# Moving the PSUM evictions of projection units behind the softmax evictions in a 16-head attention loop

## The diff under test

In `quad_of_16`, ScalarE's high part of the units finished in place 0 goes from ahead of the copy of head 1's transposed probabilities and the exponentials of head 1 of the next quad to behind both. On VectorE the low part of these units goes from ahead of the scores of head 2, the copy of head 2's probabilities and the reciprocal to behind all three. In quad 1, VectorE's low parts and output rows of what was finished in the last place of quad 0 go behind the scores of head 0, as they are in the other quads. All instructions stay, with their semaphores.

```diff
--- before.py
+++ after.py
@@ -526,10 +526,10 @@
                     if more:
                         exps(ne, nq, 0)
                     attn_hi_after(el, q, 0)
-                    hi_of_slot(el, q, 0)
                     probs_out(el, q, 1)
                     if more:
                         exps(ne, nq, 1)
+                    hi_of_slot(el, q, 0)
                     hi_of_slot(el, q, 1)
                     if more:
                         exps(ne, nq, 2)
@@ -722,21 +722,18 @@
                     probs_out(el, q, 0)
                     recip(el, q, 1)
                     lows_of_slot_behind(el, q, 2)
-                    if q == 1:
-                        lows_of_slot_behind(el, q, 3)
                     if more:
                         scores_out(ne, nq, 0)
-                    if q != 1:
-                        lows_of_slot_behind(el, q, 3)
+                    lows_of_slot_behind(el, q, 3)
                     if more:
                         scores_out(ne, nq, 1)
                     attn_lo_after(el, q, 0)
-                    lo_of_slot(el, q, 0)
                     if more:
                         scores_out(ne, nq, 2)
                     probs_out(el, q, 2)
                     if more:
                         recip(ne, nq, 0)
+                    lo_of_slot(el, q, 0)
                     lo_of_slot(el, q, 1)
                     for u in finished(SLOTS[q][2]):
                         if u[0] == "o" and exists(el, u):
```

## The program it belongs to

```python
def _L0_xattn_ref(values, keys, query, mask, Wv, bv, Wk, bk, Wq, bq, Wo, bo):
    EMBED = 512
    HEADS = 16
    HEAD_DIM = EMBED // HEADS
    N, L, E = values.shape
    H, D = (HEADS, HEAD_DIM)
    v = (values @ Wv + bv).reshape(N, L, H, D)
    k = (keys @ Wk + bk).reshape(N, L, H, D)
    q = (query @ Wq + bq).reshape(N, L, H, D)
    energy = jnp.einsum('nqhd,nkhd->nhqk', q, k)
    energy = jnp.where(mask == 0, jnp.float32(-1e+20), energy)
    attn = jax.nn.softmax(energy / np.sqrt(D), axis=3)
    out = jnp.einsum('nhqk,nkhd->nqhd', attn, v).reshape(N, L, E)
    return out @ Wo + bo
...
x = x + _L0_xattn_ref(ctx_1024, ctx_1024, _layernorm(x, axis=-1), mask_Bx1x1xS2_if1, ...)
x = x + _L0_ffn_ref(_layernorm(x, axis=-1), ...)      # 512 -> 2048 -> 512, ternary weights
x = x + _L1_xattn_ref(_layernorm(x, axis=-1), ctx_1024, mask_BxS2_bk0, ...)   # 8 heads
x = x + _L1_ffn_ref(_layernorm(x, axis=-1), ...)      # routed experts and a shared FFN
```

## Where the time went without the edit

| | |
|---|---|
| time, median of 3 | 2243.0 us (2240.86 to 2243.36) |
| profiled execution, its own time | 2243.0 us |
| its span | 2241.3 us |
| TensorE matmuls (PE) busy | 2065.7 us, 92% |
| VectorE (DVE) busy | 1286.5 us, 57% |
| ScalarE (ACT) busy | 1075.6 us, 48% |
| GpSimd (POOL) busy | 780.2 us, 35% |
| mean granted TensorE clock | 0.963 |

### Profiler output for the unedited kernel

How to read it: one execution, slowest core, us unless ns; L and a number is a source line. 1 busy time by engine, 2 the same in 40 slices (tenths; PEclk the granted TensorE clock), 3 DMA queues, 4 the chain that set the end, 5 groups by cost and what they waited for, 6 DMA issues and landing times. The chain is left out here.

```text
span 2241.3 us, 47529 instructions
## 1 busy us (share of the span) xinstructions
PE 2065.7 (92%) x14976; PEld 1581.7 (71%) x14976; DVE 1286.5 (57%) x3831; ACT 1075.6 (48%) x2781; POOL 780.2 (35%) x1435
## 2 busy tenths in 40 slices
PE   5999999999993699999958999999999799999986
PEld 4888888888872444444437888888888678888744
DVE  4667667667662677777736656565655433333354
ACT  4776776767764544444424444444444322222134
POOL 2544554545543566666522122222221112111100
PEclk8999999999996799999978999999999999999999
DMA  5111212111005122222140121212120382222100
GB/s 171 53 42 51 70 41 80 40 50 71 19 30 221 47 71 70 70 66 63 59 161 31 39 77 38 76 38 76 38 76 19 114 281 77 78 84 70 66 1 0
DMA packets 91368, 158.31 MB, mean 71 GB/s; under 512 B 11248, under 2 KB 21488, under 8 KB 90752
## 3 DMA queue, kind: packets, MB, share of 16 engines
q1 hardware_dynamic: 91264, 157.10, 20.5%
HBM read 123.50 MB, written 33.57 MB: 70 GB/s over the span
## 5 line engine op out<-in xcount | busy, mean ns | idle before, releaser
L402 POOL TENSOR_SCALAR a_probs<-a_probs,a_rinv 128x256 f32<-128x256 f32 x512 | 237.6, 483 | 300.6 <-DVE a_rinv L628 300.6
L489 ACT ACTIVATE a_probs<-a_probs,a_negm 128x256 f32<-128x256 f32 x512 | 254.7, 501 | 126.9 <-DVE a_negm L612 126.2
L402 POOL TENSOR_SCALAR c_probs<-c_probs,c_rinv 128x256 f32<-128x256 f32 x128 | 67.2, 535 | 392.4 <-DVE c_rinv L628 392.4
L612 DVE CUSTOM_DVE_ANT_0 a_probs<-a_s,a_mbias 128x256 f32<-128x256 f32 x512 | 191.6, 417 | 10.8 <-PE a_s L879 10.7
L621 DVE COPY a_pT<-a_pt 128x512 f32<-128x512 f32 x128 | 88.4, 691 | 167.8 <-PE a_pt L896 167.7
L1203 ACT ACTIVATE b_raw<-b_g,b_xs 128x512 f32<-128x512 f32 x128 | 88.1, 688 | 184.0 <-PE b_g L1374 159.3
L896 PE MATMUL a_pt<-a_ident,a_probs 128*128 128x128 f32 x1024 | 158.1, 278 | 16.2 <-POOL a_probs L402 6.8
L489 ACT ACTIVATE c_probs<-c_probs,c_negm 128x256 f32<-128x256 f32 x256 | 127.4, 502 | 90.3 <-DVE c_negm L612 90.3
L896 PEld LDWEIGHTS a_pt<-a_ident,a_probs 128*128 128x128 f32 x1024 | 124.3, 143 | 36.3 <-issue 13.0
L1286 DVE SCALAR_TENSOR_TENSOR b_raw<-b_u,b_xs,b_raw 128x512 f32<-128x512 f32 x128 | 96.1, 751 | 66.9 <-PE b_u L1374 37.9
L1374 PE MATMUL b_g<-b_wg,b_raw 128*128 128x512 bf16 x512 | 132.4, 381 | 1.4 <-ACT b_raw L1194 1.4
(11 more groups left out here) (296 smaller groups left out, 4711.7 us busy)
## 6 DMA issues: line engine op xcount, KB each, us to landing
m_ew<-in_L_ffn_w_dram SPq DMA_DIRECT2D x24, 512.0 KB, 8.8
a_cbuf<-in_ctx_dram SPq DMA_DIRECT2D x16, 512.0 KB, 5.1
a_xbuf<-in_x_dram SPq DMA_DIRECT2D x16, 512.0 KB, 4.2
a_resb<-in_x_dram SPq DMA_DIRECT2D x16, 512.0 KB, 3.7
x<-a_resb SPq DMA_DIRECT2D x16, 512.0 KB, 2.8
b_xbuf<-x SPq DMA_DIRECT2D x32, 256.0 KB, 2.7
b_raw<-x SPq DMA_DIRECT2D x32, 256.0 KB, 2.7
x<-b_raw SPq DMA_DIRECT2D x32, 256.0 KB, 2.0
```

What stands on the lines that cost most here:

```text
L402: last = nc.gpsimd.tensor_scalar(pr, pr, rinv[:, s, r:r + 1], 0.0, ALU.mult, ALU.add)
L489: nc.scalar.activation(pr, pr, ACT.Exp, bias=negm[:, s, h % 2, t:t + 1], scale=-1.0, accum_out=ssum[:, s, QT * (h % 2) + t:QT * (h % 2) + ...
L612: nc.vector.tensor_tensor_reduce(out=probs[:, s, h % 2, t], in0=s_bank[h][:, t * SEQ:(t + 1) * SEQ], in1=mbias[:, el.par], scale=-sm_scale ...
```

## Timing with the edit

The edit cost 1.4% of the run time.

The kernel with the change takes 2275.6 us (median of 5 runs, 2272.97 to 2278.58) against 2243.4 us: ratio 1.0143, 95% interval 1.0129 to 1.0157, so 32.2 us slower. The profiled execution took 2276.8 us.

A forecast was written before the change was run, and what follows sets the result against it. The prediction took TensorE, busy throughout the first attention phase, as the bound. Waits of 2.5 us in quad 1 and 0.1 to 0.2 in quad 0 made 2.6 us, 15 times, about 39, 38 taken: 2281 us (2262 to 2291).

The forecast's parts named there:

- TensorE is the bound: First attention phase: TensorE busy for all of a 150 us stretch, so reordering VectorE and ScalarE can only make it wait.
- The first term: Quad 1: VectorE takes head 0's scores ahead of tc1's low part and o1's rows; v0 loses about 0.85 us.
- The second term: Quad 1: tx0's late parts free its bank later, so tx1 begins 2.5 us late in all, the 0.85 us included.
- The third term: Quad 0: the same lateness with tc0 and tc1, there a wait of 0.1 to 0.2 us.
- The sum: Whole attention loop: 2.6 us lost per element, 15 times, about 39 us, of which 38 were taken; nothing behind regains it.
- The way to the other side: Earlier scores and exponentials pull softmax forward, moved operations fall into gaps: about 2238 us; chance of faster 0.03.

## Afterwards

### Why the prediction was right, and where its sum was too large

Forecast were 2281 us (2262 to 2291), and slower with a chance of 0.94; measured were 2275.6 us, 32.2 us slower where 38 were forecast. The main cause of the slowdown is that VectorE's low part of the unit tx0, and its eviction of tc1 and o1, free PSUM banks for a TensorE that is busy all the time in this loop, and both now come later than TensorE wants the banks. It waits 1.5 us per element for tx0's bank and 0.7 us for tc1's, 22.6 and 9.9 us in all, where it waited for neither before. With tx0's low part alone moved the kernel took 2263.6 us, and with the eviction of tc1 and o1 alone moved 2252.6 us, against 2242.4.

- **TensorE is the bound, so a reordering of the others can only cost: right.** Before the change it was busy for 150.00 of 150 us in the middle of the phase, after it for 141.88, at full clock both times. The earlier scores of head 0 in quad 1, tried alone, gave nothing back: the kernel took 2252.6 us against 2242.4, and an element 40.79 us instead of 39.93.
- **The first term, 0.85 us per element in quad 1, because tc1's low part and o1's rows now stand behind the scores of head 0: right.** v0 begins 3.18 us behind the quad's scores instead of 2.33, and with this move alone an element took 0.86 us more.
- **The second term, tx1 2.5 us late in all, because tx0's low part stands behind the copy of head 2: right (2.58 us).** The forecast named two late parts, ScalarE's high part and VectorE's low part, and let the copy of head 2 and the low part set the moment. That is what the runs show: with VectorE's low part moved alone the kernel took 2263.6 us, with both moved 2262.4 us, so beside VectorE's move ScalarE's is free. At the copy of head 2 VectorE stands 2.29 us idle until TensorE has made that head's transposes, with the low part behind it. The Trainium skill, "PSUM — Partial Sum Buffer", section "Engine vs sequencer instructions", says that the queues of ScalarE and VectorE are strictly first in, first out. The trace with VectorE's low part moved alone agrees: the high part of tx0 was done at 437.39, and VectorE stood idle for 1.19 us up to 439.29, yet the low part began at 439.98, behind the copy.
- **The third term, 0.1 to 0.2 us in quad 0: wrong, it is nothing.** With both late parts in quad 0 alone the ratio to the kernel before was 0.9998 (0.9988 to 1.0007), and an element took 39.92 us against 39.93. After the whole change tc1 and o1 begin 4.62 and 5.13 us behind tc0 (435.37 and 435.88 against 430.75), and 4.63 and 5.14 before (414.07 and 414.58 against 409.44). In quad 0 the late low part stands behind the copy of head 2 too, but its bank is wanted only in the last place of the quad, by tc1: the low part ended at 435.09, 0.28 us ahead of tc1. In quad 1 the bank is wanted one place earlier, by tx1, right behind the transposes for which that copy waits. The forecast gave no working for this term beyond likening it to quad 1.
- **The sum, 2.6 us per element, 15 times, 39 us, of which 38 were taken: too large by 6.** An element took 42.40 us instead of 39.93, 2.47 us more: quad 0 adds nothing, and 0.1 us of tx1's delay is made good right behind it (the next transposes of probabilities begin 1.90 us behind tx1, at 449.87, instead of 1.99, at 466.04). The first of the 15 rounds lost only 1.80 us (its tx1 at 66.48 instead of 64.68), so the last tx1 stands 36.2 us later than before (659.94 against 623.77). Up to there nothing behind gives the loss back, as forecast. The last element has nothing to fill its waits, and TensorE's clock is not full in it: before the change it was granted 0.50 from 663.66 to 669.66, after two stretches of 2 us in which TensorE was busy for 0.66 and 1.12. From its second scores to the end of the phase the same work took 34.77 us before and 33.42 after. The windows view of before:

```profile
657.66:692.43 34.77, 26.09 (x181) 16.19 (x180) 13.30 (x49) 13.31 (x42) 11.65 (x22) 0.71 0.04 16
```

  of after:

```profile
693.74:727.16 33.42, 24.96 (x181) 15.34 (x180) 13.33 (x49) 13.32 (x42) 11.65 (x22) 0.74 0.05 17
```

  and of the kernel with both late parts in quad 0 alone, whose loop keeps the time of before:

```profile
656.89:689.79 32.90, 24.23 (x181) 14.78 (x180) 13.30 (x49) 13.32 (x42) 11.71 (x22) 0.79 0.05 17
```

  The 181 matmuls were granted 0.71, 0.74 and 0.79 of full speed on average, a mixture of the two levels of 2.4 and 1.2 GHz. In the seven profiles of this case the stretch took from 31.50 us (granted 0.84) to 34.90 us (0.71), and the first and the third of these lines differ by 1.9 us with the same loop ahead of them. So the 1.35 us between these two executions go with the granted clock, and it is not shown that the change brought them; no experiment was made on this. The phase ends 34.7 us later; the phases behind it, which are the same in both kernels, took 0.9 us less (1547.94 against 1548.87), which makes the 33.8 us between the profiled spans. The last 1.6 us to the medians' 32.2 are within the spread between runs of one kernel (2272.97 to 2278.58).
- **The way to the other side, in which the earlier softmax lets the moved operations fall into gaps: it did not happen.** The reciprocal that lets GpSimd normalise the next quad's first probabilities came 7.78 us behind the scores of quad 1 (447.09 against 439.31), where it had come at 6.89 (464.86 against 457.97): it stands behind the same copy of head 2, so it is later, not earlier. Only the scores of head 0 came earlier, 1.14 us behind TensorE's start of them instead of 1.98; those of head 1, behind the moved operations, already came later, at 3.04 instead of 2.66.

A trap lies beside this result. ScalarE's move alone, without VectorE's, took 2272.6 us against 2242.4, nearly the whole change's cost, though it costs nothing beside VectorE's. Alone it makes VectorE stand at a low part whose high part is not there (1.34 us idle in quad 0), which pushes the copy of head 2 behind it, and TensorE waits 1.00 us for that copy's bank there and 1.11 us at tx1 in quad 1.

### What to carry to other kernels

Where one engine is busy all the time, take the operations of the others that free its buffers, and write for each the moment at which the buffer is wanted: an operation may move freely up to that moment (quad 0 here) and costs its full lateness, once per round, behind it (quad 1). Do not move such an operation behind one that waits for the bound engine itself, as the copy of head 2 does here. Where one engine waits for the other's result, do not put off the first one's part alone: ScalarE's high part put off alone cost 30 us. Put off together with VectorE's low part it cost nothing beyond the 20 us of VectorE's move.

### What the runs showed that was not expected

- The idle time that the waits view gives TensorE is less than its lateness: 22.6 and 9.9 us make 32.5, while the last tx1 began 36.2 us later. The Trainium skill, "Perfetto Trace Analysis", section "Tensor Engine Instruction (MATMUL, LD_WEIGHTS)", says that the ends of TensorE's instructions are estimated, not observed. The trace fits that: v0 begins at 442.49, right behind the rows of o1 whose bank it needs (442.43), but ahead of the shown end of tx0 (441.97 and 0.65 us), so no idle time is shown for this wait, though it adds 0.11 us to the 0.74 us by which tx0 is late. The time from the start of a piece of work to its start in the next element (2.47 us longer) tells the loss, and the sum of idle times (0.68 and 1.52 us) understates it.
- VectorE's mask operation, one per element, took 520 ns in the median after the change and 289 ns before, with the same operands. In the median it took 522 and 531 ns in the two other kernels with VectorE's low part of tx0 late, and 287 to 288 ns in the three without. Before and after the change it falls into a row of GpSimd's operations on the probabilities, at another moment of it. It is off the path here, and what stretches it was not tried.
